# The low-rank gate term of two modulated MLP layers as one bfloat16 product over 96 stacked rows

## The chip, the cores and the metric

The kernel runs as one program on the 8 cores of one Trainium2 chip, without any exchange between them. Two cores share one sequence of 512 tokens and do most of its work twice; in the last layers each keeps half of the queries. The metric is the device time of the slowest core, in microseconds (us).

## The reference, cut to what matters

Eight residual layers follow each other (ssm, ffn, local attention, ffn, latent attention, modulated, shared-key attention, modulated). The modulated layer, which is number 5 and number 7, is this:

```python
x = _rmsnorm(hidden_states, ln1_w)
attn = _attention(x, Wq, Wk, Wv, Wo)
mod = MOD_SCALE * jnp.tanh(attn @ A)            # [tokens, R], R = 16, MOD_SCALE = 0.1
h = _rmsnorm(residual, ln2_w)
gate_pre = h @ W_in_base.T + mod * (h @ A) @ B  # B is [R, 1024]
gate = jax.nn.silu(gate_pre)
up = h @ W_up_base.T
mlp_out = gate * up @ W_down.T
return residual + mlp_out
```

`mod * (h @ A) @ B` is the rank term: per token 16 numbers, times a 16 x 1024 matrix.

## The kernel before, in words

Activations are worked on in two halves of 256 tokens (H = 256). The order of all work is a hand-written list of stages (`PLAN`, made by `make_plan`); each engine walks that list and issues its own part of each stage, so a stage's place in the list is its place in each engine's queue. Attention runs in steps (`step`, `step_on`), with other stages put into the gaps between steps; row maxima of the scores are found 11 steps ahead (`LEAD`), and for every four steps ("a quad") GpSimd splits the maxima into three bfloat16 parts (`peaks_split`) which SyncE's queue then writes as three more rows of the query stack (`peak_rows`, line 1889). By the list, this is 7 steps ahead of the quad's first use.

All products whose numbers must be right to float32 run either as float32 products, each of which the trace shows as two matmul instructions, or, for the attention scores, as one bfloat16 product over stacked rows: six pairs of three-part splits of both factors (`TERMS16`), 6 x 16 = 96 rows.

The modulated layers' MLP has these stages, for half `s`:

- `rank`: TensorE forms `h @ A` and `attn @ (Wo A)` into a PSUM bank, 16 rows each (lines 1005 to 1017, matmuls at line 763); ScalarE takes tanh into `modT` (line 1648); VectorE forms 0.1 times the product of both in `rankT[0:16]` (line 1412). `rankT` and `mod_b` (which holds B) have 128 rows, of which GpSimd set 112 to zero beforehand (`rank_blank`, lines 1853 and 1860).
- `hid`, j = 0 to 3: one block of 256 hidden channels. TensorE does 4 float32 "up" products (line 763), then for each of two chunks 2 float32 gate products (line 1041) and one float32 rank product of `mod_b` and `rankT`, 128 rows (line 1046). In block 0 it waits for `rankT` ahead of its first rank product. ScalarE takes tanh (line 1643), VectorE two more operations (lines 1421 and 1430). Two PSUM banks (`score`) take turns.
- `down`: 16 float32 products with `W_down` (line 1059).

It runs three times: layer 5 half 0, layer 5 half 1, and layer 7 (each core's own 256 tokens). That makes 12 `hid` blocks and 24 rank products, or 48 matmul instructions.

Preparation: `wo_a` forms `Wo A` on TensorE and VectorE copies it to `mod_oa` and scales `mod_a` in place (lines 1440 to 1447). `fetch_small` in the gap of step 14 of the local attention loads B and other small weights (line 1882), on SyncE's queue. `scale_mod` scales six weight tiles on GpSimd in gaps of the local attention, every third step from step 17.

Of the kernel before, what the change touches and what calls it, by code (L numbers as in the profile page):

```python
# [16 lines left out]
P = 128  # L17
# [29 lines left out]
TERMS8 = [(a, b) for a in range(3) for b in range(3)]  # L47
TWO_ONES = 1 + 0x3F80 / 2 ** 23
# [196 lines left out]
def make_plan():  # L245
# [24 lines left out]
    for n in range(3 * DK):  # L270
        gaps.setdefault(2 * (FIRST[2, 0, 0] + 17 + 3 * n), []).append(("scale_mod", n))
    for i in range(5):
        gaps.setdefault(2 * (FIRST[4, 0, 0] + 4 * i + 2) + 1, []).append(("fetch_shared", i))
# [146 lines left out]
def build(nc, d, out, values):  # L420

    with ExitStack() as ctx:
# [44 lines left out]
        mod_oa = sb("mod_oa", [P, DK, RANK])  # L467
# [21 lines left out]
        mod_b, at = cut(small, at, [P, FF])  # L489
        lat_vb, at = cut(small, at, [P, D])  # L490
        lat_ob, at = cut(small, at, [P, D])

# [8 lines left out]
        modT, at = cut(wide[:, 0, :], at, [RANK, H])  # L501
        rankT, at = cut(wide[:, 0, :], at, [P, HALVES, H])
# [31 lines left out]
        rest_last = sb("rest_last", [HEADS, P])  # L534
        part_last = sb("part_last", [HEADS, 3, P], BF16)
# [55 lines left out]
        rank_blank = signal("rank_blank")  # L591
# [165 lines left out]
        with nc.Block() as block:  # L757

            @block.tensor
            def _(pe):  # L760
# [247 lines left out]
                def rank(l, s):  # L1008

                    src, cols = mlp_input(l, s)  # L1010
                    b = ring("rank", l, s)
                    b.wait_free(pe)
                    pe.wait_ge(*oa_ready.at("oa"))
                    product(b.t[0:RANK, H:2 * H], [(mod_a[:, k, :], src[:, k, cols]) for k in range(DK)])
                    pe.wait_ge(*ring("hT", l, s).act.at(("hT", l, s)))
                    product(b.t[0:RANK, 0:H], [(mod_oa[:, k, :], hT[:, k, tokens(s)]) for k in range(DK)])\
                        .then_inc(*b.fill(("rank", l, s), "dve"))

                def hid(l, s, j):
# [4 lines left out]
                    if j == 0:  # L1024
                        if kind == "modulated":
                            pe.wait_ge(*scaled.at("all"))
                        else:
# [9 lines left out]
                    for c in range(2):  # L1037
                        o = slice((2 * j + c) * P, (2 * j + c + 1) * P)
                        ts = slice(c * H, c * H + H)
                        for k in range(DK):  # L1040
                            last = nc.tensor.matmul(b.t[:, 0, ts], gate_w[i][:, k, o], src[:, k, cols], start=k == 0,  # L1041
                                                    stop=kind != "modulated" and k == DK - 1)
                        if kind == "modulated":
                            if j == 0 and c == 0:
                                pe.wait_ge(*ring("rank", l, s).dve.at(("rank", l, s)))
                            last = nc.tensor.matmul(b.t[:, 0, ts], mod_b[:, o], rankT[:, s, :], start=False, stop=True)  # L1046
# [146 lines left out]
            def _(dve):  # L1193
# [214 lines left out]
                def rank(l, s):  # L1408
                    b = ring("rank", l, s)
                    dve.wait_ge(*mod_done.at((l, s)))  # L1410
                    dve.wait_ge(*rank_blank.at("rank"))
                    nc.vector.scalar_tensor_tensor(rankT[0:RANK, s, :], b.t[0:RANK, H:2 * H], 0.1, modT[:, :],
                                                   ALU.mult, ALU.mult).then_inc(*b.dve.next(("rank", l, s)))
# [26 lines left out]
                def wo_a():  # L1440
                    b = ring("wo_a")
                    dve.wait_ge(*b.filled.at("oa"))
                    drain(b, nc.vector.tensor_copy(mod_oa[:, :, :], b.t[:, 0:DK * RANK].rearrange("p (k r) -> p k r", k=DK)), "oa")
                    dve.wait_ge(*mod_in.at("all"))
                    for k in range(DK):
                        last = nc.vector.tensor_scalar(mod_a[:, k, :], mod_a[:, k, :], mod_ln[:, 1, k:k + 1], None, op0=ALU.mult)
                    last.then_inc(*oa_ready.next("oa"))
# [90 lines left out]
            def _(act):  # L1538
# [106 lines left out]
                def rank(l, s):  # L1645
                    b = ring("rank", l, s)
                    act.wait_ge(*b.filled.at(("rank", l, s)))
                    nc.scalar.activation(modT[:, :], b.t[0:RANK, 0:H], ACT.Tanh).then_inc(*mod_done.next((l, s)))
# [114 lines left out]
            def _(pool):  # L1763
# [69 lines left out]

                def peaks_split(q):
# [9 lines left out]
                for stage in PLAN:  # L1844
# [11 lines left out]
                    if name == "added" and args == [3, HALVES - 1]:  # L1856

                        for s in range(HALVES):
                            pool.wait_ge(*ring("down", 3, s).filled.at(("down", 3, s)))
                        alone(rank_blank, "rank", nc.gpsimd.memset, rankT[:, :, :], 0.0)  # L1860
# [4 lines left out]
                    if name == "scale_mod":  # L1865
                        scale_mod(*args)
                    if name in LEVELS and on_pool(*args[1:], LEVELS.index(name)):
# [11 lines left out]
            def _(sp):  # L1879
# [34 lines left out]
                for stage in PLAN:  # L1914
# [7 lines left out]
                    if name == "fetch_small":  # L1922
# [7 lines left out]
                        sp.wait_ge(*rank_blank.at("b"))  # L1930
                        fetch(small_in, "all", whole([(mod_qkv, "mod_qkv"), (mod_b[0:RANK, :], "mod_b"), (lat_vb, "lat_vb"),
# [142 lines left out]
```

## Time and profile before

| | us |
|---|---|
| median of 3 runs | 747.94 |
| lowest and highest run | 743.43, 750.39 |
| profiled execution, span of the slowest core (core 1) | 743.6 |
| spans of the 8 cores | 718.9 to 743.6 |
| TensorE busy on core 1 | 664.5 (89%) |
| VectorE, ScalarE, GpSimd busy on core 1 | 405.4, 283.8, 142.0 |

The profiled execution is one run of the program; of its own time only the span is shown, from the first to the last instruction of core 1, and what lies around the span isn't. The span is 4.3 us (0.6%) below the median of the three runs and next to the lowest one. All rows are of core 1. "Idle before" is the idle time of an engine ahead of an instruction with, behind the arrow, who ended it.

### The profile page before, as it was taken

The numbers are of one execution on the slowest core, as the hardware profiler recorded it, in microseconds if no ns is written. First come the engines' busy times: TensorE is split into PE (matmuls) and PEld (weight loads), VectorE is DVE, ScalarE is ACT, GpSimd is POOL, SyncE is SP. The second block draws the span as 40 slices with busy tenths as digits, with TensorE's granted clock in tenths as the row PEclk, the third lists the DMA queues.
The fourth block names the chain that finished last, engine by engine and source line by source line (L and its number), as shares of the span: only waits on it lengthen the run. The fifth ranks groups of instructions, "written<-read, shape, count | busy, mean of one in ns | idle before, by whom it ended". The sixth has DMA issues, their size and how long they took to land.

```text
span 743.6 us, 10781 instructions; the slowest of 8 cores (718.9 to 743.6 us)
## 1 busy us (share of the span) xinstructions
PE 664.5 (89%) x4027; PEld 392.2 (53%) x4027; DVE 405.4 (55%) x856; ACT 283.8 (38%) x462; POOL 142.0 (19%) x236
## 2 busy tenths in 40 slices
PE   7989999699999999958999679999986999867998
PEld 5346787423444468823445346834774344543567
DVE  3664435589888634438882532292433887465212
ACT  2731112136677741311766142127100177621620
POOL 4605010311561100031121211011001112141100
PEclk9878888658999999965999778979997599976899
DMA  8920003413200000463117003200301200153000
GB/s 254 263 72 0 1 0 47 50 22 46 61 3 2 2 1 1 54 72 45 45 45 80 8 3 48 37 2 2 64 1 39 26 2 2 21 73 37 3 1 14
DMA packets 28499, 28.83 MB, mean 39 GB/s; under 512 B 8360, under 2 KB 25000, under 8 KB 27808
## 3 DMA queue, kind: packets, MB, share of 16 engines
q1 hardware_dynamic: 27376, 25.66, 18.9%
q0 software_dynamic: 1072, 2.49, 2.1%
q8 instruction: 32, 0.52, 0.3%
q14 instruction: 19, 0.16, 0.1%
HBM read 13.64 MB, written 0.26 MB: 19 GB/s over the span
## 4 chain that ended last, share of the span: by engine, by line
PE 75%; DVE 13%; ACT 3%; DMA 3%; issue 3%; POOL 1%; SPq 1%; DVEq 0%; ACTq 0%
PE pv L981 11%; PE score L763 10%; PE score L957 10%; PE row L763 9%; PE row L893 9%; PE row L1059 7%; PE score L1041 7%; DVE peaks L1364 5%; DMA stacks<-part 2%; PE row L992 2%; PE row L770 2%; PE score L1046 1%; PE score L1151 1%; PE pv L763 1%; PE row L928 1%
## 5 line engine op out<-in xcount | busy, mean ns | idle before, releaser
L1364 DVE TENSOR_REDUCE peaks<-row 128x1 f32<-128x512 f32 (+3 forms) x336 | 192.6, 621 | 43.5 <-PE row L893 23.7
L1605 ACT ACTIVATE probs<-score 128x1024 f32<-128x1024 f32 (+1 forms) x168 | 165.2, 984 | 84.8 <-PE score L957 58.0
L893 PE MATMUL row<-stacks 96*128 96x512 bf16 (+3 forms) x336 | 121.9, 431 | 15.1 <-DMA stacks<-part 7.0
L957 PE MATMUL score<-stacks 99*128 99x256 bf16 (+1 forms) x672 | 112.5, 283 | 3.8 <-DMA stacks<-peak_part 3.3
L981 PE MATMUL pv<-probs,values 128*17 128x256 f32 (+1 forms) x1344 | 105.1, 386 | 6.0 <-ACT oT L1627 4.1
L957 PEld LDWEIGHTS score<-stacks 99*128 99x128 bf16 x672 | 60.5, 102 | 60.4 <-issue 47.7
L763 PE MATMUL score<-nT,wide 128*128 128x256 f32 x240 | 63.9, 416 | 4.2 <-DVE exact L1269 2.6
L1770 POOL TENSOR_TENSOR peak_rest<-peak_rest,peak_part 8x128 f32<-8x128 f32 (+1 forms) x44 | 18.4, 418 | 237.1 <-ACT peak_rest L1619 236.9
L893 PEld LDWEIGHTS row<-stacks 96*128 96x128 bf16 x336 | 35.6, 107 | 52.3 <-DVE peaks L1364 34.2
L1421 DVE SCALAR_TENSOR_TENSOR silu_g<-silu_g,score 128x512 f32<-128x512 f32 x28 | 19.2, 687 | 74.7 <-ACT silu_g L1643 37.8
L763 PEld LDWEIGHTS score<-nT,wide 128*128 128x128 f32 x240 | 49.3, 209 | 15.0 <-issue 7.6
L981 PEld LDWEIGHTS pv<-probs,values 128*17 128x17 f32 x1344 | 22.5, 96 | 65.2 <-issue 40.6
L1770 POOL TENSOR_TENSOR rstd<-veps,minus_half 128x2 f32<-128x2 f32 x16 | 11.7, 729 | 228.6 <-DVE veps L1219 228.6
L1059 PE MATMUL row<-wide,stacks 128*128 128x256 f32 x224 | 52.7, 396 | 0.8 <-DVE rest L1295 0.8
L1041 PE MATMUL score<-nT,wide 128*128 128x256 f32 x192 | 49.7, 398 | 0.0
L1059 PEld LDWEIGHTS row<-wide,stacks 128*128 128x128 f32 x224 | 44.5, 199 | 7.7 <-DVE rest L1295 1.2
L1388 DVE RECIPROCAL recip<-row 128x8 f32<-128x8 f32 x44 | 9.0, 204 | 71.5 <-PE row L992 71.5
L1618 ACT ACTIVATE peak_part<-row 8x128 bf16<-8x128 f32 (+1 forms) x44 | 11.7, 265 | 82.6 <-PE row L928 82.6
L1041 PEld LDWEIGHTS score<-nT,wide 128*128 128x128 f32 x192 | 38.6, 201 | 5.9
L1639 ACT ACTIVATE silu_g<-score,ff_scale 128x256 f32<-128x256 f32 x32 | 13.4, 471 | 67.0 <-PE score L1041 67.0
L763 PE MATMUL row<-nT,small 128*128 128x256 f32 (+1 forms) x96 | 30.3, 473 | 0.7 <-ACT nT L1541 0.7
L770 PE MATMUL row<-ident,nrm 128*128 128x128 f32 x64 | 12.6, 331 | 19.6 <-DVE nrm L1234 13.9
(196 smaller groups left out, 807.2 us busy)
## 6 DMA issues: line engine op xcount, KB each, us to landing
stacks<-part SPq DMA_DIRECT2D x75, 128.0 KB
stacks<-in_ff_ug SPq DMA_DIRECT2D x1, 2048.0 KB, 13.6
stacks<-peak_part SPq DMA_DIRECT2D x120, 2.0 KB
stacks<-part POOLq DMA_DIRECT2D x15, 128.0 KB, 4.7
stacks<-part SPq DMA_DIRECT2D x19, 64.0 KB
stacks<-in_ff_down SPq DMA_DIRECT2D x1, 1024.0 KB, 9.5
wide<-in_mod_in SPq DMA_DIRECT2D x1, 1024.0 KB, 7.6
wide<-in_mod_up SPq DMA_DIRECT2D x1, 1024.0 KB, 9.9
```

Of the source, the lines that this page charges most:

```text
L763: last = nc.tensor.matmul(dst, w, v, start=i == 0, stop=i == len(pairs) - 1)
L770: last = nc.tensor.transpose(by_half(b)[:, c, t * P:t * P + P], src[:, t0 + t, c * P:c * P + P], ident[:, :])
L893: last = nc.tensor.matmul(b.t[:, 0:keys - k0], query(m, STACK, t), keys_of(l)[0:STACK, head_of_keys(kind, h), k0:keys], start=True, stop=k ...
L957: last = nc.tensor.matmul(dst, keys_of(l)[0:STACK + 3, head_of_keys(kind, h), kt * P:kt * P + P], src, start=True, stop=not masked)
L981: last = nc.tensor.matmul(b.t[32 * c:32 * c + VW, q0:H], values_at(l)[:, kt, hk, :], probs[:, n % 2, c, q0:], start=kt == 0, stop=kt == la ...
L992: last = nc.tensor.transpose(b.t[:, t * P:t * P + P], oT[:, q % 2, t * P:t * P + P], ident[:, :])
L1041: last = nc.tensor.matmul(b.t[:, 0, ts], gate_w[i][:, k, o], src[:, k, cols], start=k == 0, stop=kind != "modulated" and k == DK - 1)
L1059: last = nc.tensor.matmul(by_half(b)[:, t, :], hidden[s][:, j, t * P:t * P + P], down_w[i][:, j, :], start=j == 0, stop=j == FJ - 1)
L1364: ins = nc.vector.tensor_reduce(peak_of(m, t), b.t[:, 0:keys], AX.X, ALU.max, negate=True)
L1421: link(nc.vector.scalar_tensor_tensor(gate, gate, 1.0, b.t[:, 0, :], ALU.add, ALU.mult))
L1605: nc.scalar.activation(probs[:, n % 2, :, q0:], b.t[:, :, :].rearrange("p a (b t) -> p (a b) t", b=2)[:, :, q0:], ACT.Exp, scale=(8.0 if M ...
L1770: op(*args, **more).then_inc(*sig.next(key))
```

## The change

The rank term becomes one bfloat16 product per chunk, over 96 rows. B is loaded six times under each other (`b_rest`, 96 rows) and split into three bfloat16 parts, so that each group of 16 rows of `b_stack` ends up with the part that `TERMS16` names; GpSimd does this in seven operations (`split_b`), in the gaps of steps 38, 41, ... 56 of the local attention. For the token side `mod_a` and `mod_oa` are repeated six times in their columns, so that the `rank` stage's products come out with 96 equal row groups, and VectorE splits them: after the product with tanh, five more operations. Which part stays in which row group is decided by the per-row factors `rank_terms` (0, 1 or -1), which `wo_a` makes from sums over rows of the identity matrix. In `hid` the two rank products move behind all four gate products of the block, and block 0's wait moves with them. The two zeroing memsets of GpSimd and the waits on them go. `rest_last` and `part_last` move from tiles of their own into `wide`.

```diff
+RANK_ROWS = RANK * len(TERMS16)
+SPLITS_B = 7
...
+    for n in range(SPLITS_B):
+        gaps.setdefault(2 * (FIRST[2, 0, 0] + 38 + 3 * n), []).append(("split_b", n))
...
-                    product(b.t[0:RANK, H:2 * H], [(mod_a[:, k, :], src[:, k, cols]) for k in range(DK)])
+                    product(b.t[0:RANK_ROWS, H:2 * H], [(mod_a_rows[:, k, :], src[:, k, cols]) for k in range(DK)])
                     pe.wait_ge(*ring("hT", l, s).act.at(("hT", l, s)))
-                    product(b.t[0:RANK, 0:H], [(mod_oa[:, k, :], hT[:, k, tokens(s)]) for k in range(DK)])\
+                    product(b.t[0:RANK_ROWS, 0:H], [(mod_oa[:, k, :], hT[:, k, tokens(s)]) for k in range(DK)])\
...
                         for k in range(DK):
-                            last = nc.tensor.matmul(b.t[:, 0, ts], gate_w[i][:, k, o], src[:, k, cols], start=k == 0,
+
+                            last = nc.tensor.matmul(b.t[:, 0, ts], gate_w[i][:, k, o], src[:, k, cols],
+                                                    start=k == 0 and (kind != "modulated" or c == 0),
                                                     stop=kind != "modulated" and k == DK - 1)
-                        if kind == "modulated":
-                            if j == 0 and c == 0:
-                                pe.wait_ge(*ring("rank", l, s).dve.at(("rank", l, s)))
-                            last = nc.tensor.matmul(b.t[:, 0, ts], mod_b[:, o], rankT[:, s, :], start=False, stop=True)
+                    if kind == "modulated":
+                        if j == 0:
+                            pe.wait_ge(*rank_ready.at((l, s)))
+                        for c in range(2):
+                            o = slice((2 * j + c) * P, (2 * j + c + 1) * P)
+                            last = nc.tensor.matmul(b.t[:, 0, c * H:c * H + H], b_stack[:, o], rank_stack[:, s, :],
+                                                    start=False, stop=c == 1)
...
                     dve.wait_ge(*mod_done.at((l, s)))
-                    dve.wait_ge(*rank_blank.at("rank"))
-                    nc.vector.scalar_tensor_tensor(rankT[0:RANK, s, :], b.t[0:RANK, H:2 * H], 0.1, modT[:, :],
-                                                   ALU.mult, ALU.mult).then_inc(*b.dve.next(("rank", l, s)))
+                    drain(b, nc.vector.scalar_tensor_tensor(rank_rest[:, :], b.t[0:RANK_ROWS, H:2 * H], 0.1, modT[:, :],
+                                                            ALU.mult, ALU.mult), ("rank", l, s))
+                    for i in range(2):
+                        link(nc.vector.tensor_copy(rank_part, rank_rest[:, :]))
+                        link(nc.vector.scalar_tensor_tensor(rank_rest[:, :], rank_part, rank_terms[:, i:i + 1], rank_rest[:, :],
+                                                            ALU.mult, ALU.add))
+                    nc.vector.tensor_copy(rank_stack[:, s, :], rank_rest[:, :]).then_inc(*rank_ready.next((l, s)))
...
-                    drain(b, nc.vector.tensor_copy(mod_oa[:, :, :], b.t[:, 0:DK * RANK].rearrange("p (k r) -> p k r", k=DK)), "oa")
+                    groups = len(TERMS16)
+                    for k in range(DK):
+                        last = nc.vector.tensor_copy(mod_oa[:, k, :].rearrange("p (n r) -> p n r", n=groups),
+                                                     b.t[:, k * RANK:k * RANK + RANK].unsqueeze(1).broadcast_to([P, groups, RANK]))
+                    drain(b, last, "oa")
                     dve.wait_ge(*mod_in.at("all"))
                     for k in range(DK):
-                        last = nc.vector.tensor_scalar(mod_a[:, k, :], mod_a[:, k, :], mod_ln[:, 1, k:k + 1], None, op0=ALU.mult)
-                    last.then_inc(*oa_ready.next("oa"))
+                        nc.vector.tensor_scalar(mod_a_rows[:, k, :].rearrange("p (n r) -> p n r", n=groups),
+                                                mod_a[:, k, :].unsqueeze(1).broadcast_to([P, groups, RANK]),
+                                                mod_ln[:, 1, k:k + 1], None, op0=ALU.mult)
+                    for column, (g0, g1), negate in ((0, (3, 6), True), (1, (5, 6), True), (2, (1, 3), False), (3, (2, 3), False),
+                                                     (4, (4, 5), False)):
+                        last = nc.vector.tensor_reduce(rank_terms[:, column:column + 1],
+                                                       ident[0:RANK_ROWS, RANK * g0:RANK * g1], AX.X, ALU.add, negate=negate)
+                    link(last)
+                    nc.vector.tensor_tensor(rank_terms[:, 2:3], rank_terms[:, 2:3], rank_terms[:, 4:5], ALU.add)\
+                        .then_inc(*oa_ready.next("oa"))
...
-                    nc.scalar.activation(modT[:, :], b.t[0:RANK, 0:H], ACT.Tanh).then_inc(*mod_done.next((l, s)))
+                    nc.scalar.activation(modT[:, :], b.t[0:RANK_ROWS, 0:H], ACT.Tanh).then_inc(*mod_done.next((l, s)))
...
+                def split_b(n):
+
+                    if n == 0:
+                        pool.wait_ge(*small_in.at("all"))
+                        pool.wait_ge(*oa_ready.at("oa"))
+                    i, what = divmod(n, 3)
+                    if what == 0:
+                        out, sig = (b_part, pool_link) if i < 2 else (b_stack, b_ready)
+                        alone(sig, "all", nc.gpsimd.tensor_copy, out, b_rest[:, :])
+                    elif what == 1:
+                        alone(pool_link, "b", nc.gpsimd.tensor_scalar, b_part, b_part, rank_terms[:, 2 + i:3 + i], None, op0=ALU.mult)
+                    else:
+                        alone(pool_link, "b", nc.gpsimd.tensor_tensor, b_rest[:, :], b_rest[:, :], b_part, ALU.subtract)
...
-                        alone(rank_blank, "b", nc.gpsimd.memset, mod_b[:, :], 0.0)
...
-                        alone(rank_blank, "rank", nc.gpsimd.memset, rankT[:, :, :], 0.0)
...
-                        sp.wait_ge(*rank_blank.at("b"))
-                        fetch(small_in, "all", whole([(mod_qkv, "mod_qkv"), (mod_b[0:RANK, :], "mod_b"), (lat_vb, "lat_vb"),
+                        fetch(small_in, "all", whole([(mod_qkv, "mod_qkv"), *((b_rest[RANK * n:RANK * n + RANK, :], "mod_b") for n in range(len(TERMS16))), (lat_vb, "lat_vb"),
                                                        (lat_ob, "lat_ob")]))
```

## Rows read from the trace of the kernel before

**Rows 1.** The page, chain that ended last, shares of the span by engine.

```profile
PE 75%; DVE 13%; ACT 3%; DMA 3%; issue 3%; POOL 1%; SPq 1%; DVEq 0%; ACTq 0%
```

**Rows 2.** Busy time in the three modulated MLP stages; the last figures are PEclk, DMA share, GB/s.

```profile
457.10:483.10 26.00, 26.00 (x121) 22.82 (x121) 8.32 (x13) 4.40 (x8) 1.31 (x2) 1.00 0.39 50
529.30:554.40 25.10, 25.10 (x121) 22.08 (x120) 7.83 (x13) 3.59 (x7) 0.00 (x0) 1.00 0.21 32
715.90:740.30 24.40, 24.40 (x113) 21.20 (x112) 5.93 (x9) 2.76 (x5) 0.00 (x0) 1.00 0.00 0
```

**Rows 3.** The chain in order of time, 715 to 741 us: start, us, what.

```profile
718.78 0.43 PE score L1046 x2
```

**Rows 4.** Line 1046, its weight loads: duration ns min/median/max, first and last start.

```profile
L1046 PEld LDWEIGHTS score<-wide,small x48: 190/190/190, 459.6 to 732.9; 128*128 128x128 f32 x48
```

**Rows 5.** Timeline of the local attention, 238 to 239.5 us: start, us, what.

```profile
238.41 0.61 PE L957 MATMUL score<-stacks 99*128 99x256 bf16 x4
...
238.86 0.60 PE L893 MATMUL row<-stacks 96*128 96x512 bf16 x2
...
239.39 0.41 PE L981 MATMUL pv<-probs,values 128*17 128x256 f32 x4
```

**Rows 6.** The chain in order of time, 533 to 535 us.

```profile
533.87 0.80 PE row L763 x8
```

**Rows 7.** Timeline around two rank stages (layer 5 half 1, layer 7).

```profile
530.05 0.40 DVE L1412 SCALAR_TENSOR_TENSOR wide<-row,wide 16x256 f32<-16x256 f32 x1
...
531.98 0.59 PE L1046 MATMUL score<-wide,small 128*128 128x256 f32 x2
...
716.50 0.41 DVE L1412 SCALAR_TENSOR_TENSOR wide<-row,wide 16x256 f32<-16x256 f32 x1 [4.75 <-ACT wide L1648]
...
718.62 0.59 PE L1046 MATMUL score<-wide,small 128*128 128x256 f32 x2
```

**Rows 8.** VectorE's groups by shape: busy us, mean ns, idle before.

```profile
L1421 DVE SCALAR_TENSOR_TENSOR silu_g<-silu_g,score 128x512 f32<-128x512 f32 x28 | 19.2, 687 | 74.7 <-ACT silu_g L1643 37.8 <-ACT silu_g L1639 37.0
...
L1225 DVE SCALAR_TENSOR_TENSOR wide<-x,own_w,wide 128x256 f32<-128x256 f32 x2 | 1.0, 484 | 0.1
...
L1273 DVE CAST part<-exact 128x256 bf16<-128x256 f32 x2 | 0.6, 294 | 0.1
```

**Rows 9.** Timeline, layer 5 half 0: SyncE's queue writes stacks of half 1.

```profile
456.10 13.86 SPq L744 DMA_DIRECT2D stacks<-part  x7
```

**Rows 10.** The chain in order of time, whole span, its longest wait for a stack transfer.

```profile
669.23 7.39 DMA stacks<-part
```

**Rows 11.** GpSimd's groups by shape: busy us, mean ns, idle before.

```profile
L1770 POOL TENSOR_SCALAR wide<-wide,mod_ln 128x1024 f32<-128x1024 f32 x4 | 11.4, 2846 | 0.7 <-POOL peak_part L1770 0.7
...
L1770 POOL MEMSET small<- 128x1024 f32 x1 | 1.1, 1104 | 0.6 <-PE pv L763 0.6
```

**Rows 12.** GpSimd's timeline in the local attention, at steps near 45.

```profile
235.37 0.41 POOL L1770 TENSOR_TENSOR peak_rest<-peak_rest,peak_part 8x128 f32<-8x128 f32 x1 [5.22 <-ACT peak_rest L1619]
```

**Rows 13.** TensorE's waits from 175 to 262 us: us in total, times, longest; the longest row.

```profile
PE row L992 <- DVE peaks L1364: 1.0, 1, 1.0
```

**Rows 14.** SyncE's queue in the local attention: start, us, what.

```profile
190.10 0.41 SPq L1882 DMA_DIRECT2D small<-in_mod_b  x1
...
197.26 60.97 SPq L1889 DMA_DIRECT2D stacks<-peak_part  x30
```

**Rows 15.** Timeline around wo_a: the next VectorE instruction, and ScalarE's that uses its result.

```profile
113.19 0.42 DVE L1298 TENSOR_TENSOR rest<-row,part 64x256 f32<-64x256 f32 x1
...
116.07 0.41 ACT L1571 ACTIVATE part<-rest 64x256 bf16<-64x256 f32 x1
```

**Rows 16.** Span and mean granted clock of three cores.

```profile
core 0: 738.0 us, clock 0.868
core 1: 743.6 us, clock 0.858
core 2: 718.9 us, clock 0.903
```

More of the change, by code:

```diff
@@ L466, in build @@
         mod_a = sb("mod_a", [P, DK, RANK])
-        mod_oa = sb("mod_oa", [P, DK, RANK])
+        mod_a_rows = sb("mod_a_rows", [P, DK, RANK_ROWS])
+        mod_oa = sb("mod_oa", [P, DK, RANK_ROWS])
+        rank_terms = sb("rank_terms", [RANK_ROWS, 5])
         mod_ln = sb("mod_ln", [P, 2, DK])
@@ L488, in build @@
         mod_qkv, at = cut(small, 0, [P, DK, 3 * D])
-        mod_b, at = cut(small, at, [P, FF])
+        b_rest, at = cut(small, at, [RANK_ROWS, FF])
         lat_vb, at = cut(small, at, [P, D])
         lat_ob, at = cut(small, at, [P, D])
+        b_part = small[0:RANK_ROWS, at:at + FF // 2].bitcast(BF16)
+        b_stack = small[0:RANK_ROWS, at + FF // 2:at + FF].bitcast(BF16)
         sh_q, at = cut(wide[:, 0, :], 0, [P, DK, 2, D])
@@ L500, in build @@
         nT_own, at = cut(wide[:, 0, :], at, [P, DK, H])
-        modT, at = cut(wide[:, 0, :], at, [RANK, H])
-        rankT, at = cut(wide[:, 0, :], at, [P, HALVES, H])
+        modT, at = cut(wide[:, 0, :], at, [RANK_ROWS, H])
+        rank_rest, at = cut(wide[:, 0, :], at, [RANK_ROWS, H])
+        rank_part = wide[0:RANK_ROWS, 0, at:at + H // 2].bitcast(BF16)
+        rank_stack = wide[0:RANK_ROWS, 0, at + H // 2:at + H // 2 * (1 + HALVES)].bitcast(BF16)
+        rank_stack = rank_stack.rearrange("p (s t) -> p s t", s=HALVES)
+        at += H // 2 * (1 + HALVES)
+        rest_last, at = cut(wide[:, 0, :], at, [HEADS, P])
+        part_last = wide[0:HEADS, 0, at:at + 3 * P // 2].bitcast(BF16).rearrange("p (r q) -> p r q", r=3)
         x = sb("x", [P, TT, D])
@@ L533, in build @@
         peaks_last = sb("peaks_last", [P, HEADS])
-        rest_last = sb("rest_last", [HEADS, P])
-        part_last = sb("part_last", [HEADS, 3, P], BF16)
         peak_rest = sb("peak_rest", [4 * HT, 2, P])
@@ L590, in build @@
         small_in = signal("small_in")
-        rank_blank = signal("rank_blank")
+        b_ready = signal("b_ready")
+        rank_ready = signal("rank_ready")
         shared_in = signal("shared_in")
@@ L1026, in hid @@
                             pe.wait_ge(*scaled.at("all"))
+                            pe.wait_ge(*b_ready.at("all"))
                         else:
@@ L1852, in _ @@
                             pool.wait_ge(*fold_bank(u).filled.at(("fold", u)))
-                        alone(rank_blank, "b", nc.gpsimd.memset, mod_b[:, :], 0.0)
                         for s in range(HALVES):
                             clear_first(2, s)
-                    if name == "added" and args == [3, HALVES - 1]:
-                        for s in range(HALVES):
-                            pool.wait_ge(*ring("down", 3, s).filled.at(("down", 3, s)))
-                        alone(rank_blank, "rank", nc.gpsimd.memset, rankT[:, :, :], 0.0)
                     if name == "nT" and MIXED[args[0]] in ATTENTION:
@@ L1866, in _ @@
                         scale_mod(*args)
+                    if name == "split_b":
+                        split_b(*args)
                     if name in LEVELS and on_pool(*args[1:], LEVELS.index(name)):
```

## The prediction, made before the change was run

> **What bounds the kernel now.** I read the chain that ended last first, to see whose time counts. Three quarters of it are TensorE [rows 1], so a cut on TensorE is worth something if it falls where TensorE is never waiting. That is read next, from the busy time in the three stretches of the modulated MLP: in all three TensorE is busy for the whole stretch (26.0, 25.1 and 24.4 us), at a granted clock of 1.00 of full speed, 2.4 GHz, while VectorE and ScalarE have 8 us and 4 us or less of work [rows 2]. The reader is to see that these 75 us are TensorE's alone: what is taken from TensorE here is taken from the span. The chain in order of time then gives the pace: two rank instructions, one float32 product, take 0.43 us, 0.216 each [rows 3].
>
> **What goes.** Line 1046 has 48 matmul instructions [rows 4], 24 float32 products. At 0.43 us each they hold TensorE for 24 x 0.432 = 10.4 us, all of it on the path.
>
> **What comes in their place.** 24 bfloat16 products of 256 columns. At full clock, in the local attention, four such products with weights of 128 columns take 238.86 - 238.41 = 0.45 us, 0.11 each, loads included [rows 5]. Next to float32 work two things could make them dearer. First the load of the next float32 weights, which takes 0.19 us [rows 4] and now has a matmul of only 0.11 us to hide beside. But eight float32 instructions with the same 128-column weights and only 16 columns to stream follow each other every 0.10 us [rows 6], so such loads overlap each other and need no more than 0.10 us. Second the change of type itself: from the end of the bfloat16 row products to the first float32 product there is 239.39 - (238.86 + 2 x 0.22) = 0.1 us [rows 5], which may also be another wait. Bounds per block of two products: 0.22 us if nothing is added, 0.42 if 0.1 is lost on the way in and on the way out. I take 0.25, near the dense pace, since [rows 6] excludes the load. Per block 0.865 - 0.25 = 0.615 us go, over 12 blocks 7.4 us; ends 5.4 and 7.7.
>
> The Trainium skill (TensorE: Matmul & The Clock Gate, "What overlaps and what doesn't") says that weight loads overlap running matmuls only if they go to other row groups. By that rule each of the 24 loads of some 0.10 us would stand by itself and 2.4 us of the gain would be gone. The rows say otherwise: loads of 0.19 us on all 128 rows [rows 4] fit a pace of 0.216 us with matmuls on the same rows [rows 3], and the sum above doesn't use the rule.
>
> **The longer chain of VectorE, three times.** Before, one product of 0.41 us makes `rankT`. It ends at 716.91 in layer 7, and TensorE comes to its first rank product at 718.62; in layer 5 half 1 it ends at 530.45 and is wanted at 531.98 [rows 7]. Layer 5 half 0 is spaced like layer 7. The slack is 1.7, 1.7 and 1.5 us. The change adds three conversions and two products with a per-row factor, 96 x 256, each waiting for the one before it. The nearest rows are 0.29 us for a conversion and 0.48 for such a product of 256 columns [rows 8], so 3 x 0.294 + 2 x 0.484 = 1.85 us, with 0.04 us for each of five hand-overs 2.05 us. The move behind the other chunk's gate products gives back 4 x 0.216 = 0.86 us. So 1.7 + 0.86 - 2.05 = 0.5 us are left over in two places and 0.3 in the third: nothing is paid, but only because of the move. Lower end: nothing again, since TensorE can't start earlier than its own queue lets it. Upper end: if each of the five took the 0.69 us of a 512-column product [rows 8], the chain would be 3.65 us and TensorE would wait 1.1 + 1.1 + 1.3 = 3.5 us. I take nothing, the operations having 256 columns. Behind the lengthened chain on VectorE stand the left-over parts of the next attention's projections; ScalarE uses them after block 0's tanh or just ahead of it, and they are needed as stacks 20 us later. TensorE's wait at block 0 has only its two rank products and the next blocks behind it, which is the 3.5 us already counted. The `rank` products get 96 weight columns in place of 16; 128-column loads keep the 0.216 us pace too [rows 3], so nothing, at most 3 x 0.1 us for a load that isn't hidden.
>
> **What is late next.** With 2.4 us less ahead of it, layer 5 half 1 starts its row scores at about 480.7 instead of 483.1. It needs the stacks that SyncE's queue finishes issuing at 456.10 + 13.86 = 469.96 [rows 9]; the longest wait for such a transfer on the whole chain is 7.39 us [rows 10], so they are there by 477.4. Layer 6 and the end follow their `down` one after the other, with nothing else to wait for. I see no transfer that takes the gain back.
>
> **GpSimd.** Seven new operations of 96 x 1024. Nearest rows: 2.85 us for a scaling, 1.10 for a memset, both of 1024 columns [rows 11]; the sum lies between 7.7 and 20 us. I take 2.85 for the scalings and subtractions and 1.6 for the conversions, 16 us. They stand in the queue ahead of the peak splits of five quads. Each quad leaves 5.2 us of idle time [rows 12], room for the 1.3 operations that fall into it, and a split peak is wanted only 7 steps, some 11 us, later. The six scalings of the steps before did the same thing at the same spacing, and the longest wait of TensorE there is 1.0 us, for VectorE [rows 13]. So nothing; if the cover were gone, 2.85 us for each of five quads, 14 us. The two memsets that go (1.10 us for the larger [rows 11]) stand far ahead of the use of what they clear and delay nobody; their removal gives nothing.
>
> **Fetches.** Five more on SyncE's queue, 0.41 us each and 0.46 apart [rows 14], put the queue 2.3 us later, to about 193.8. The peak rows behind them go out at 197.26 [rows 14], and are early by themselves. Nothing; at most 2.3 us once.
>
> **`wo_a` on VectorE.** One more copy, five short sums, one addition, wider scalings: 1.1 to 2.1 us more by rows of 0.15 to 0.29 us. VectorE's next result was done at 113.61 and ScalarE used it at 116.07 [rows 15], so up to 2.5 us are free. Nothing.
>
> **The sum.** Against the span of 743.6 us: 743.6 - 7.4 = 736.2 us. I keep 7.2 of it, 0.2 us for small losses at the loads and waits. The span lies 4.3 us below the median of the runs, so on the median the forecast is 747.9 - 7.2 = 740.7 us, a change of -0.96%.
>
> **Rivals.**
> 1. Mixing types costs 0.2 us per block. For it: the 0.1 us in [rows 5], on either side of a block. Against it: [rows 6], where loads keep up. Then 12 x 0.45 = 5.4 us are gained: 742.5 us.
> 2. The chain of VectorE is later than I think and takes the place of the wait that was covered. For it: only 0.3 to 0.5 us of slack. Against it: it would need operations of 0.69 us. Price up to 3.5 us: 744.2 us.
> 3. The granted clock falls differently when everything after 457 us moves by a few us. For it: cores with the same program differ, 0.858 on core 1 and 0.903 on core 2, by 24.7 us, and even cores 0 and 1, on one sequence, by 5.6 us [rows 16]. Against it: the three stretches that change are at full clock throughout [rows 2]. Five or six us either way: 735 or 746 us.
> 4. The other side: the splits of B hold up the peak splits on GpSimd. It decides from the point at which a peak split is late by more than about 6 us, which is what 11 us of lead leaves after 1.3 us on GpSimd and 3 us of transfer; two splits of B back to back, when they come out longer than 2.85 us, would do it. Price 5 x 2.85 = 14.3 us: 747.9 - 7.2 + 14.3 = 755.0 us. Against it: the scalings before did no harm [rows 13].
>
> That the change doesn't do what it says isn't open: the float32 rank products have no other place to stay.
>
> **How the numbers follow.** Forecast with 6.4 to 7.7 us gained 0.58; rival 1 0.16; rival 2 0.07; rival 3 0.15, half to each side; rival 4 0.04. The time is that of the forecast, 740.7. The range reaches from a clock that falls well (734) to rivals 2 and 3 together with the scatter of the runs (746.5). A measurement of this kernel can tell about 1% from no change, and 1% is 7.5 us, right at the upper end of what the sum gives. So faster by over 1%: less than half of the forecast's share and of the scatter, and the good side of rival 3, 0.44. Slower by over 1% only by rival 4 and by a bad clock, 0.03. Within 1%: 0.53.
>
> **What would show it.** The two rank instructions of a block at a pace of 0.11 to 0.13 us, a block of 3.7 us where it was 4.32, 2.4 us off each of the three stretches, at a granted clock of 1.00. No wait of TensorE for VectorE at the first rank product. The new VectorE chain 2.3 to 2.6 us from its first start to its last end. No wait of TensorE for peak rows from 220 to 262 us. Wrong if the block stays above 3.9 us, if TensorE waits there, or if a stretch outside of the three grows by more than 2 us at an equal clock.

## The result, and the profile after

| | us |
|---|---|
| before, median | 747.94 |
| changed kernel, median (lowest run) | 738.84 (736.24) |
| ratio, 95% interval | 0.9896 [0.9861, 0.9932] |
| forecast | 740.7, ratio 0.9904 |

By the ratio the change makes the kernel 1.04% faster, 7.8 us of 747.9 with an interval from 5.1 to 10.4; the two medians lie 9.1 us apart. In run 5, on another chip, the ratio was 0.9855 [0.9822, 0.9887]. The ratios leave out executions in which the cores of one die had a lower granted clock than the others, and as cores 4 to 7 had one in the profiled execution of the changed kernel (0.860 against 0.890, medians), its span of 736.0 us on core 4 isn't set against [rows 1]'s. The rows below are of core 3, or of core 5 where its clock was 1.00.

The page of the changed kernel (core 4), engines and the chain that ended last:

```profile
PE 655.6 (89%) x4003; PEld 387.2 (53%) x4003; DVE 411.5 (56%) x878; ACT 283.7 (39%) x462; POOL 153.8 (21%) x241
...
PE 75%; DVE 14%; ACT 3%; DMA 3%; issue 3%; POOL 1%; SPq 1%; DVEq 0%; ACTq 0%
```

TensorE has 24 matmul instructions fewer (the 24 float32 products were 48, the bfloat16 ones are 24), and the chain has the shares of [rows 1]: nothing has taken TensorE's place as the bound.

Core 3, busy time in the MLP of layer 5 half 0, from just ahead of its first up product to the end of its last down product; then its chain in order of time:

```profile
437.90:461.50 23.60, 23.60 (x116) 20.29 (x115) 10.16 (x18) 4.41 (x8) 1.31 (x2) 1.00 0.46 57
```

```profile
438.13 1.73 PE score L776 x8
439.85 1.73 PE score L1056 x8
441.58 0.22 PE score L1064 x2
441.80 1.73 PE score L776 x8
```

This answers to [rows 2] and [rows 3], and there is still no gap. The two rank products of a block together hold TensorE for 0.22 us where each alone held it for 0.43; a block goes from 4.32 us (1.73 + 1.73 + 2 x 0.43) to 3.67 or 3.68 (441.80 - 438.13).

What the stage gains as a whole is read from the starts of instructions in the timeline: the last four products of `rank`, the first up product, the first product of `down`. First the kernel before on core 1, then the changed one on core 3:

```profile
456.18 1.03 PE L763 MATMUL row<-hT,mod_oa 128*16 128x256 f32 x4
457.14 1.99 PE L763 MATMUL score<-nT,wide 128*128 128x256 f32 x8
...
476.24 7.07 PE L1059 MATMUL row<-wide,stacks 128*128 128x256 f32 x32
```

```profile
437.10 1.03 PE L776 MATMUL row<-hT,mod_oa 128*96 128x256 f32 x4
437.96 1.89 PE L776 MATMUL score<-nT,wide 128*128 128x256 f32 x8
...
454.39 7.07 PE L1078 MATMUL row<-wide,stacks 128*128 128x256 f32 x32
```

From the first up product to `down` it was 19.10 us and is 16.43, 2.67 less. The rank products of the four blocks account for 4 x 0.64 = 2.56 of them. The other 0.1 us goes at the first up products of block 0, and one more 0.1 us ahead of them: the last four products of `rank` begin 0.96 us before the first up product in the old kernel and 0.86 in the new one. Both come together with the 96 weight columns that the `rank` products now have in place of 16; with the move alone (run 1) 0.96 and 19.10 us stay. No run changes the number of columns by itself, so that they are the cause isn't shown. This stage is 2.77 us shorter, the other two are 2.76 and 2.70 us shorter in the same way. That is 8.2 us of TensorE's time in all, the same on every core that is at full clock there.

Core 5, timeline of the same stage, which answers to [rows 7]:

```profile
453.54 0.42 DVE L1430 SCALAR_TENSOR_TENSOR wide<-row,wide 96x256 f32<-96x256 f32 x1 [5.51 <-ACT wide L1683]
453.99 0.29 DVE L1433 CAST wide<-wide 96x256 bf16<-96x256 f32 x1
454.32 0.48 DVE L1434 SCALAR_TENSOR_TENSOR wide<-wide,rank_terms 96x256 f32<-96x256 bf16 x1
454.58 1.89 PE L1056 MATMUL score<-nT,wide 128*128 128x256 f32 x8
...
455.67 0.29 DVE L1436 CAST wide<-wide 96x256 bf16<-96x256 f32 x1
456.09 0.31 PEld L1064 LDWEIGHTS score<-wide,small 96*128 96x128 bf16 x2
456.30 0.38 PE L1064 MATMUL score<-wide,small 96*128 96x256 bf16 x2
```

VectorE's chain lasts 455.96 - 453.54 = 2.42 us and ends 0.34 us ahead of the product, and 0.13 us ahead of the load of the product's weights. These weights are the parts of B and don't depend on the chain, but the load stands behind the same wait in TensorE's queue. In layer 5 half 1 the chain ends only 0.07 us ahead of the product, and the load is held up:

```profile
524.21 1.89 PE L1056 MATMUL score<-nT,wide 128*128 128x256 f32 x8
525.58 0.29 DVE L1436 CAST wide<-wide 96x256 bf16<-96x256 f32 x1
525.92 0.12 PEld L1064 LDWEIGHTS score<-wide,small 96*128 96x128 bf16 x2 [0.23 <-DVE wide L1436]
525.94 0.38 PE L1064 MATMUL score<-wide,small 96*128 96x256 bf16 x2
```

This wait of 0.23 us costs TensorE nothing. The product starts 525.94 - 524.21 = 1.73 us behind the start of the gate products, where it was 456.30 - 454.58 = 1.72 in half 0, and block 0 takes 3.67 us in all three stages. A load that isn't held starts 0.21 us ahead of its product (456.30 - 456.09); the held one has lost this head start and no more.

GpSimd's groups by shape, the seven splits of B:

```profile
L1805 POOL TENSOR_SCALAR small<-small,rank_terms 96x1024 bf16<-96x1024 bf16 x2 | 5.8, 2923 | 0.2
...
L1805 POOL TENSOR_TENSOR small<-small 96x1024 f32<-96x1024 f32 x2 | 4.3, 2128 | 0.2
...
L1805 POOL CAST small<-small 96x1024 bf16<-96x1024 f32 x3 | 3.1, 1032 | 0.3 <-POOL peak_part L1805 0.2
```

Together 13.2 us, 5.8 + 4.3 + 3.1, where the prediction took 16 from [rows 11].

### The profile page after: what moved, and what is told of

It is laid out like the page before. It is cut to its first block, busy times and chain, and to the rows that moved or that the text cites. A ratio compares the mean times of both kernels' runs of the same rounds, so it can differ in the third digit from the quotient of the medians.

```text
span 736.0 us, 10764 instructions; the slowest of 8 cores (711.8 to 736.0 us)
## 1 busy us (share of the span) xinstructions
PE 655.6 (89%) x4003; PEld 387.2 (53%) x4003; DVE 411.5 (56%) x878; ACT 283.7 (39%) x462; POOL 153.8 (21%) x241
## 4 chain that ended last, share of the span: by engine, by line
PE 75%; DVE 14%; ACT 3%; DMA 3%; issue 3%; POOL 1%; SPq 1%; DVEq 0%; ACTq 0%
PE pv L994 11%; PE score L776 11%; PE score L970 10%; PE row L776 9%; PE row L906 8%; PE row L1078 7%; PE score L1056 7%; DVE peaks L1383 5%; DMA stacks<-part 2%; PE row L1005 2%; PE row L783 2%; PE score L1170 1%; PE pv L776 1%; PE row L941 1%; DVE nrm L1253 1%
## 5 line engine op out<-in xcount | busy, mean ns | idle before, releaser
L776 PE MATMUL score<-nT,wide 128*128 128x256 f32 x240 | 63.5, 414 | 4.2 <-DVE exact L1288 2.6
L1078 PE MATMUL row<-wide,stacks 128*128 128x256 f32 x224 | 54.2, 404 | 0.8 <-DVE rest L1314 0.8
L1056 PE MATMUL score<-nT,wide 128*128 128x256 f32 x192 | 48.4, 398 | 0.0
## 6 DMA issues: line engine op xcount, KB each, us to landing
stacks<-in_ff_ug SPq DMA_DIRECT2D x1, 2048.0 KB, 13.2
```

Of the source, the lines that this page charges most:

```text
L776: last = nc.tensor.matmul(dst, w, v, start=i == 0, stop=i == len(pairs) - 1)
L1078: last = nc.tensor.matmul(by_half(b)[:, t, :], hidden[s][:, j, t * P:t * P + P], down_w[i][:, j, :], start=j == 0, stop=j == FJ - 1)
```

## The experiments

Theory: the gain is TensorE's time in the 12 blocks, nothing else; the move behind the gate products pays for the longer chain of VectorE and is worth nothing itself; everything else is hidden. Rivals: type mixing, the chain, the clock and GpSimd, as in the prediction. Runs 1 to 4 were on one chip, 5 to 8 together, 9 and 10 together; a ratio is to the kernel before on the same chip. Runs 6 and 7 are one execution each and run 8 has no ratio. Line numbers in an edited kernel shift by a few.

**1. The move alone, from the kernel before.**

```diff
-                        if kind == "modulated":
-                            if j == 0 and c == 0:
-                                pe.wait_ge(*ring("rank", l, s).dve.at(("rank", l, s)))
-                            last = nc.tensor.matmul(b.t[:, 0, ts], mod_b[:, o], rankT[:, s, :], start=False, stop=True)
+                    if kind == "modulated":
+                        if j == 0:
+                            pe.wait_ge(*ring("rank", l, s).dve.at(("rank", l, s)))
+                        for c in range(2):
...
+                            last = nc.tensor.matmul(b.t[:, 0, c * H:c * H + H], mod_b[:, o], rankT[:, s, :],
+                                                    start=False, stop=c == 1)
```

> The kernel before, with only the move: the two float32 rank products of a block stand behind its four gate products, and block 0's wait with them. Theory (the gain is the shorter product, 12 x 0.64 us, and the move only makes room for the longer chain of VectorE): no change, within 1 us of the kernel before, block pitch 4.32 us, line 1046's successor still 0.43 us a pair, no wait of TensorE for rankT in either kernel. Rival (the wait for the rank chain was costing something before, and the move is part of the gain): 1 to 3 us faster than before.

Ratio 1.0026 [0.9965, 1.0087]. Core 0, the chain in order of time:

```profile
441.14 1.92 PE score L763 x8
443.06 1.73 PE score L1041 x8
444.79 0.86 PE score L1049 x4
```

The four float32 rank instructions still take 0.86 us, and from the first up product to `down` the three stages take 19.10, 18.26 and 17.37 us in this run as in the kernel before (run 9). The order alone is worth nothing.

**2. The bfloat16 products in the old place**, each behind its own chunk's gates.

```diff
-                    if kind == "modulated":
-                        if j == 0:
-                            pe.wait_ge(*rank_ready.at((l, s)))
-                        for c in range(2):
...
+                        if kind == "modulated":
+                            if j == 0 and c == 0:
+                                pe.wait_ge(*rank_ready.at((l, s)))
+                            last = nc.tensor.matmul(b.t[:, 0, ts], b_stack[:, o], rank_stack[:, s, :], start=False, stop=True)
```

> The changed kernel, with each bfloat16 rank product back behind its own chunk's gate products, as before, and block 0's wait there too. Theory: type changes cost nothing, so blocks 1 to 3 keep 3.68 us though they change type four times in place of twice; block 0 waits for the chain of VectorE, 0.8 us, 1.1 us and 0.8 us in the three stages, 2.7 us in all, so 0.3 to 0.4% slower than the changed kernel and still 0.6 to 0.8% faster than the kernel before. Rival (a change of type costs 0.1 us): blocks 1 to 3 take 3.9 us, another 2.4 us.

Ratio 0.9897 [0.9822, 0.9972]. The waits of the weight loads, and core 5's chain:

```profile
PEld score L1061 <- DVE wide L1432: 2.7, 3, 1.1
```

```profile
446.30 1.73 PE score L776 x8
448.03 0.86 PE score L1056 x4
448.89 0.11 PE score L1061
449.01 0.87 PE score L1056 x4
449.87 0.11 PE score L1061
```

Two things are to be seen. The wait that the move had covered appears in all three stages. Of the loads' 2.7 us TensorE loses 2.1, as each load is without its head start of 0.21 us too: block 0 takes 4.27, 4.53 and 4.27 us in place of 3.67. And a block with four changes between float32 and bfloat16 takes 449.98 - 446.30 = 3.68 us, as one with two changes does: a change of type costs nothing that these rows can show, and rival 1 falls. The 0.1 us that spoke for it in [rows 5] was something else; the row there can't say what.

**3. A longer chain**: four more linked conversions per stage, 0.29 us each.

```diff
-                        link(nc.vector.tensor_copy(rank_part, rank_rest[:, :]))
+                        for again in range(3):
+                            link(nc.vector.tensor_copy(rank_part, rank_rest[:, :]))
```

> The changed kernel, each of VectorE's two conversions into the scratch part done three times, four more linked operations of 0.29 us: the chain is 1.3 us longer. Theory (the cover has 0.1 us left in layer 5 half 0 and in layer 7, and is 0.2 us short in layer 5 half 1): TensorE waits 1.2, 1.5 and 1.2 us at block 0, some 4 us in all, 0.5% slower than the changed kernel. The prediction's own figures (0.5, 0.3 and 0.5 us of slack) would give 0.8 + 1.0 + 0.8 = 2.6 us.

Ratio 0.9866 [0.9807, 0.9925]. The waits of the weight loads, us in total, times and longest, then core 0's timeline in layer 5 half 0:

```profile
PEld score L1064 <- DVE wide L1437: 4.0, 3, 1.5
```

```profile
441.18 1.89 PE L776 MATMUL score<-nT,wide 128*128 128x256 f32 x8
...
445.30 0.29 DVE L1437 CAST wide<-wide 96x256 bf16<-96x256 f32 x1
...
445.64 0.39 PE L1064 MATMUL score<-wide,small 96*128 96x256 bf16 x2 [0.85 <-DVE wide L1437]
...
445.87 1.89 PE L776 MATMUL score<-nT,wide 128*128 128x256 f32 x8
```

The chain is 4 x (0.29 + 0.04) = 1.3 us longer per stage. Block 0 takes 445.87 - 441.18 = 4.69 us here, 1.0 more than the 3.67 of the changed kernel; in layer 5 half 1 it is 1.3 more and in layer 7 1.0 more. So TensorE loses 3.3 us, and 0.3, 0.0 and 0.3 us of slack had been left. With the 0.5, 0.3 and 0.5 us of the prediction the loss would have been 2.6 us; the loads' 4.0 us count the lost head start, 3 x 0.21, as well. The 3.3 us can't be seen in the time of this run, whose interval is 1.2% wide.

**4. Without the rank products.** The rank term is left out of the gates; the wait stays.

```diff
-                        for c in range(2):
-                            o = slice((2 * j + c) * P, (2 * j + c + 1) * P)
-                            last = nc.tensor.matmul(b.t[:, 0, c * H:c * H + H], b_stack[:, o], rank_stack[:, s, :],
-                                                    start=False, stop=c == 1)
```

> The changed kernel without the 24 rank products: the rank term is left out of the gate, all else (splits, chain, wait at block 0) stays. Theory: a block goes from 3.68 to 3.45 us, 0.22 us less, 12 x 0.22 = 2.7 us in all, 1.3 to 1.5% faster than the kernel before. Rival 1 of the prediction (mixing types costs 0.2 us per block beside the products): a block of the changed kernel would lose 0.42 us, 5 us in all.

Ratio 0.9865 [0.9768, 0.9961]. Core 1, the chain:

```profile
441.50 1.73 PE score L776 x8
...
444.95 1.73 PE row L776 x8
```

A block is 3.45 us (444.95 - 441.50). The two bfloat16 products thus cost 3.68 - 3.45 = 0.23 us, loads and type changes included, 12 x 0.23 = 2.8 us in all. That is what could still be had here. The time of this run is too scattered to show it.

**5 to 8. GpSimd.** The changed kernel again; the same with one more conversion or scaling ahead of each split (27.5 us of splits, `range(1)` below); with three more (56 us, `range(3)`); and with the second and third parts of B left out, so that only the last conversion stays.

```diff
                     i, what = divmod(n, 3)
+                    for again in range(1):
+                        if what == 0:
+                            alone(pool_link, "b", nc.gpsimd.tensor_copy, b_part if i < 2 else b_stack, b_rest[:, :])
+                        else:
+                            alone(pool_link, "b", nc.gpsimd.tensor_scalar, b_part, b_part, rank_terms[:, 2 + i:3 + i], None, op0=ALU.mult)
```

```diff
-    for n in range(SPLITS_B):
+    for n in (SPLITS_B - 1,):
```

> The changed kernel once more, beside the next three on one chip. Theory: 0.7 to 1.3% faster than the kernel before; a block 3.68 us, one wait of 0.2 us of TensorE for the chain of VectorE, in layer 5 half 1; at full clock each of the three stretches 2.5 us shorter than before.

> The changed kernel with GpSimd's work for the splits of B about doubled: each of the seven places does one more conversion or scaling, 28 us of splits in place of 13. Theory (a split of a quad's row maxima may be some 6 us late before TensorE notices): 28 us and the quads' own 6 us just fit into the 33 us of steps 38 to 58; no wait of TensorE for the peak rows, no change of time. Rival 4 of the prediction (the cover is nearly used up): waits of 2 to 3 us at up to five quads, 10 us or more.

> The changed kernel with three more conversions or scalings at each of the seven places, 58 us of splits in steps 38 to 56, which last about 30 us. Theory: GpSimd falls behind by some 25 to 30 us, of which 6 to 10 are covered; TensorE waits 15 to 20 us for peak rows before the local attention ends, and the span grows by as much, 2 to 3%. If it doesn't, GpSimd isn't on any path here and rival 4 could not have happened at all.

> The changed kernel with only the last of the seven operations on GpSimd: every row group of B's stack holds the leading bfloat16 part, the second and third parts of B are left out. Theory (the splits are hidden whole): no change, spans at equal clock within 2 us of the changed kernel, waits of TensorE in the local attention the same. Rival (they delay the peak rows a little everywhere): up to 2 us shorter there.

The changed kernel: 718.36 us, ratio 0.9855 [0.9822, 0.9887], no wait of TensorE for peak rows. Without the splits, cores at a granted clock of 0.90 had spans of 710.3 to 713.0 us where the changed kernel's cores had 708.5 to 715.8, so the spans show no price. The timelines show a small one. First the changed kernel (core 0), then the one without the splits (core 3), from one quad's maxima to the next:

```profile
214.45 0.25 ACT L1654 ACTIVATE peak_rest<-row 8x128 f32<-8x128 f32 x1
...
216.19 1.03 POOL L1805 CAST small<-small 96x1024 bf16<-96x1024 f32 x1 [0.16 <-POOL peak_part L1805]
...
216.45 1.25 DVE L1253 TENSOR_SCALAR nrm<-x,mv,rstd 128x256 f32<-128x256 f32 x2
...
221.25 0.25 ACT L1654 ACTIVATE peak_rest<-row 8x128 f32<-8x128 f32 x1
```

```profile
214.43 0.25 ACT L1654 ACTIVATE peak_rest<-row 8x128 f32<-8x128 f32 x1
...
216.43 0.72 DVE L1253 TENSOR_SCALAR nrm<-x,mv,rstd 128x256 f32<-128x256 f32 x2
...
220.90 0.25 ACT L1654 ACTIVATE peak_rest<-row 8x128 f32<-8x128 f32 x1
```

Of VectorE's two normalisations the first takes 0.92 us while GpSimd converts B, on all eight cores of runs 5 and 10, and 0.40 us on all eight of run 8. The row maxima behind it come later, and the way from quad to quad is 221.25 - 214.45 = 6.80 us in place of 6.47. So the splits are hidden up to 0.3 us, which they take by slowing VectorE and not by GpSimd's queue.

With 27.5 us of splits: 722.67 us, and a wait that I had not expected. Its row, TensorE's waits in the local attention:

```profile
PE score L970 <- DMA stacks<-peak_part: 3.9, 1, 3.9
```

GpSimd's timeline there (core 1), and the same place in the changed kernel (core 7):

```profile
237.41 8.70 POOL L1805 TENSOR_SCALAR small<-small,rank_terms 96x1024 bf16<-96x1024 bf16 x3
...
248.47 0.42 POOL L1805 TENSOR_TENSOR peak_rest<-peak_rest,peak_part 8x128 f32<-8x128 f32 x1
```

```profile
241.13 2.13 POOL L1805 TENSOR_TENSOR small<-small 96x1024 f32<-96x1024 f32 x1
...
243.41 0.42 POOL L1805 TENSOR_TENSOR peak_rest<-peak_rest,peak_part 8x128 f32<-8x128 f32 x1
```

ScalarE hands over the last quad's maxima at 242.05 in the longer one; the peak split starts 6.4 us later and TensorE waits 3.9 us, so a split may be late by about 6.4 - 3.9 = 2.5 us there, not by 6. In the changed kernel it is late by 243.41 - 242.85 = 0.56 us, as much on every core of runs 5 and 10. The wait also costs more than its own length: from 245 to 265 us TensorE's granted clock was 0.83 or 0.91 in the longer kernel and 1.00 in the changed one, and the stretch from the `down` of layer 1 half 1 to that of layer 3 half 0 took 173.7 us in place of 166.7 (0.8 us of it again by way of VectorE, beside a second conversion). With 56 us of splits the time is 751.58 us, 33 us more than the changed kernel, against the 15 to 20 expected; the waits of TensorE from 205 to 290 us:

```profile
PE score L970 <- DMA stacks<-peak_part: 25.4, 3, 18.1
```

So rival 4's mechanism is real, and the change stays short of it by some 2 us at the last quad.

**9 and 10. Both kernels once more, for where the rest of the gain lies.** No edit.

> The kernel before itself, for a profile beside the next one on one chip. Theory: blocks of 4.32 us, three stages 2.6 us longer each from the first up product to the first product of down than in the changed kernel, 7.8 us in all; nothing differs up to the second down of layer 3 by more than the cores differ among themselves. What the times differ by beyond 7.8 us must then stand in the stretches between the stages at another granted clock.

> The changed kernel beside the kernel before on one chip. Theory: blocks of 3.68 us, 7.8 us less in the three stages; from the second down of layer 5 to the one of layer 7 more than 2.6 us less, with a granted clock higher by 0.02 to 0.04 in the middle of the attention of layer 6 (the stretch around 575 to 625 us), if that gain seen before comes again; if it was chance, 2.6 us less and an equal clock.

The profiled executions took 727.54 and 718.00 us; spans of the cores 720.0 to 725.7 and 709.2 to 716.2, at much the same mean clock (0.894 to 0.900, 0.892 to 0.904). From the start of each `down`'s first product in the chain of each core, the median over the 8 cores of each stretch:

| from `down` to `down` | before, run 9 | changed, run 10 | difference | changed, run 5 |
|---|---|---|---|---|
| layer 1 half 1 to layer 3 half 0 | 165.5 | 166.65 | +1.1 | 166.7 |
| layer 3 half 1 to layer 5 half 0 | 164.55 | 160.2 | -4.35 | 160.6 |
| layer 5 half 0 to half 1 | 71.4 | 68.5 | -2.9 | 68.5 |
| layer 5 half 1 to layer 7 | 182.7 | 178.85 | -3.85 | 178.55 |

The last three each hold one changed MLP, worth 2.77, 2.76 and 2.70 us; run 9's expectation had 2.6 from the first up product to `down` and it was 2.67. The first holds the splits and the five fetches. Where a core had the same clock in the same windows of it (0.83 and 0.73 in the first two) it took 166.0 us with the order of before (runs 1 and 9, five cores), 166.5 with the change (runs 5 and 10, three cores) and 166.3 in run 8 without the splits (two cores). So about half of the 1.1 us are the clock's. Of the other half 0.3 us are the splits', by way of VectorE; the rest I could not put down to a row. Beyond 8.2 us, 4.35 + 2.9 + 3.85 - 8.2 = 2.9 us go in stretches whose work is the same. One such place is the beginning of layer 6's attention. Core 4, six microseconds from some 4 us behind its first row product (567.7 before, 562.4 changed); first the kernel before, then the changed one:

```profile
572.00:578.00 6.00, 6.00 (x37) 1.97 (x39) 3.15 (x6) 2.90 (x5) 1.11 (x3) 0.61 0.00 0
```

```profile
567.00:573.00 6.00, 6.00 (x55) 2.22 (x53) 4.70 (x9) 4.45 (x6) 1.11 (x3) 0.96 0.02 4
```

TensorE is busy throughout in both, with 37 and 55 instructions: the granted clock is 0.61 in one and 0.96 in the other. By the chain, the way from the first row product to the first product of line 992 (1005 in the changed kernel) is 581.79 - 567.70 = 14.09 us before and 574.74 - 562.43 = 12.31 us changed, 1.8 us less. From 575 to 625 us the clock was 1.00 on all cores of run 10 and 0.92 to 1.00 on those of run 9 (median 0.975), about as run 10's expectation asked. Why it rose earlier in the changed kernel isn't settled. The stretch from layer 5 half 1 to layer 7 had medians of 182.7 us in runs 1 and 9 and of 178.6 to 178.8 in runs 5, 6, 7 and 10, so it came back each time there; but between two cores of the first profiles at a clock of 0.90 (core 2 before, core 3 changed) it went from 178.86 us to 178.60 only.

## Why the prediction was right or wrong, step by step

- **TensorE's products.** The mechanism was right and the size under-taken: a pair was put at 0.25 us (0.22 to 0.42) and measured 0.22 to 0.23, so 0.64 us per block and 7.7 us in all, not 7.4. By the rule in the Trainium skill (TensorE: Matmul & The Clock Gate, "What overlaps and what doesn't") each of the 24 loads would stand by itself, which with 0.10 us for a load is an estimate of 3.88 us for a block; blocks take 3.68. Here the trace differs, and decides: loads on the same rows as the running products were hidden.
- **The `rank` products with 96 columns.** This term was put at nothing, or a loss of up to 0.3 us. In the runs 0.2, 0.2 and 0.1 us are gained where it stands, 0.5 us that the forecast doesn't have. So TensorE's 8.2 us lie above the upper end of 7.7 that was given for them.
- **VectorE's chain.** The operations were right, 2.42 us against 2.46 (0.41 + 2.05), and so was it that TensorE pays nothing, "but only because of the move": without the move it loses 2.1 us (run 2). The slack was mis-sized: 0.3, 0.0 and 0.3 us were left in layer 5 half 0, half 1 and layer 7, not 0.5, 0.3 and 0.5. TensorE comes to its rank products some 0.2 us sooner than the sum had it, by the term above, and where it waits it starts 0.05 us behind the end of the chain (445.64 against 445.30 + 0.29 in run 3), a hand-over that the sum doesn't have. That layer 5 half 1 came out at zero and not below is luck.
- **GpSimd.** No wait for its queue, as forecast, at 13.2 us instead of 16. "So nothing" misses the 0.3 us that one of its conversions costs by way of VectorE, a path that the prediction doesn't have. The bound of rival 4 was mis-sized too: "more than about 6 us late" is about 2.5 us at the last quad. The term that failed is the 11 us of lead, seven steps at the mean pace. In run 6 the last quad's maxima were handed over at 242.05 us and TensorE came for them at 248.98 (252.91 less the wait of 3.93), 6.9 us later: steps at the end of the local attention, with no row products ahead of them in TensorE's queue, are shorter. The price of 14.3 us fell with it: three waits, one of 18.1 us, not five equal ones.
- **`wo_a`, fetches, memsets, later transfers.** No wait of TensorE for any of them, as forecast; what of the table's first line is neither the clock's nor the splits', 0.2 or 0.3 us, is inside the 2.3 us that the prediction gave as the most for the fetches. In run 10 `wo_a` takes 0.93 us more of VectorE ahead of its next results (1.1 to 2.1 forecast), and the idle time behind it goes from 2.51 to 1.60 us. No transfer took anything back.
- **Rival 3, the clock.** In runs 9 and 10 it came in on the good side with 1.8 us at one place and some 2.9 us in all, less than the five or six of the rival, and not in the same places on all cores; against it stand some 0.5 us on the bad side in the first stretch of the table.
- **Rival 1** falls by run 2. **Rival 2** didn't happen: no product waited for the chain.
- **The number.** That 0.9904 was forecast and 0.9896 measured is in part luck. Too little for TensorE (7.2 us kept of 8.2), nothing for the splits (0.3 us lost) and nothing for the clock met in one ratio, whose interval from 5.1 to 10.4 us can't tell these apart; on the chip of run 5 the same change gave 1.45%. The share above 1%, on which the ratio just falls, had 0.44 against 0.53 for less than 1%.

## What to carry to other kernels

Where one engine is busy for the whole stage at full clock, the removed instructions times their measured pace is the gain, here 7.7 us; look also at neighbours whose shape the change alters, which brought another 0.5. A longer chain on another engine is paid for by putting its consumer later in the waiting engine's queue. The slack runs to the start of the consumer, here the product itself; a weight load that shows a wait may have lost only its head start, so read what a wait costs from the pace of the products. A lead given in steps is worth as many microseconds as the steps take where they are shortest. Work on an idle engine that nobody waits for can still cost something by slowing another one: compare the durations of its neighbours' instructions, not only the list of waits.

## What the runs showed of the hardware

- A float32 product of 256 columns holds TensorE for 0.43 us in two instructions; a bfloat16 one of 96 rows for 0.11 us, also between float32 products whose 128-column weights are being loaded (0.19 us each, [rows 4]). Going from one type to the other added nothing to a block, with two changes or four.
- While GpSimd converted 96 x 1024 values (1.03 us), a TENSOR_SCALAR of VectorE over 128 x 256 float32 values took 0.92 us; it took 0.40 us in every run without the splits, and 0.40 us beside GpSimd's scaling of bfloat16.
- A weight load held by a wait started 0.02 us ahead of its product or with it, in place of 0.21 us, and the product kept its time.
- On GpSimd, of three operations of 96 x 1024, the conversion took 1.03 us, the float32 subtraction 2.13 us and the scaling of bfloat16 by a factor per row 2.92 us: the smaller type made it no faster than [rows 11]'s float32 scaling of 128 rows, 2.85 us.
- With equal work and TensorE busy all the time, six microseconds of the same attention ran at a granted clock of 0.61 in one kernel and 0.96 in the other.
